# Moving the row statistics into the stages before them, a half-width last chunk in a routed feed-forward, and another order of VectorE's work in 64-wide attention

### What does this kernel compute?

```python
# x: (16, 256, 256); ctx: (16, 77, 256); gates tanh(g)
x = x + tanh(g_xattn[0]) * cross_attention_16x16(layernorm(x), ctx)      # stage 0
# stage 1: its own residual, causal attention, then top-2 of 8 experts
n = layernorm(x)
h = n + causal_attention(rmsnorm(n, g1))
HIDDEN = (int(2 * (4 * 256) / 3) + 63) // 64 * 64                        # 704
combine = top2_weights(softmax(rmsnorm(h, g2) @ w_router))
moe = sum_e combine[:, e] * ((silu(hn @ wg[e]) * (hn @ wu[e])) @ wd[e])   # hn = rmsnorm(h, g2)
x = x + tanh(g_ffn[0]) * (h + moe)
x = x + tanh(g_xattn[1]) * cross_attention_16x64(layernorm(x), ctx)      # stage 2
x = x + tanh(g_ffn[1]) * quantized_linear(layernorm(x))                  # stage 3
x = x + tanh(g_xattn[2]) * clipped_cross_attention_16x16(layernorm(x), ctx)  # stage 4
x = x + ...   # stage 5: experts choose 512 rows each, hidden 512
x = x + ...   # stage 6: 16x64 attention with shared keys, then a gated feed-forward
x = x + ...   # stage 7: scaled linear of layernorm(x)
```

### What does the change do?

1. The statistics of five places move. Where a stage ends and the next needs row statistics, VectorE now takes each batch's two tiles as soon as the batch is stored, inside the attention (or gated feed-forward) stage, and the 32 aggregations and GpSimd's powers stand at that stage's end. The blocks n1, n3, n5, n7 and that of h, and the block that adds h to x, are gone; the addition is done per batch in the causal attention.
2. The last chunk of the first routed feed-forward is a half: the 64 remaining gate columns and the 64 remaining up columns share one 128-column weight block, and the last down product contracts over 64 rows. Its steps are 39 instead of 40, and the split weights take 4352 instead of 4608 columns an expert.
3. In all three gated feed-forwards the rows are turned one unit earlier (-4 for -3), and gather and index move earlier too.
4. In attention with heads of 64, VectorE takes the maximum before the remainder of bank 6.

```diff
-PICK_STEPS = TOKENS * PICKED // STEP_ROWS + EXPERTS
+PICK_STEPS = TOKENS * PICKED // STEP_ROWS + EXPERTS - 1
...
+            if a.norm_next is not None:
+                pool.wait_ge(var_done, TILES)
+            if a.norm_next == "layer":
+                rstd_of_rows(nc, c, pool, pow_done, a.second)
+            elif a.norm_next == "rms":
+                rms_of_rows(nc, c, pool, pow_done)
...
+            def next_norm(b, s):
+                if a.norm_next is None:
+                    return
+                for what, _, at, steps in a.jobs:
+                    if what[:4] != "proj" or at + steps != s:
+                        continue
+                    first, n = (b.count(2, 0), 2) if what == "proj" else (b.count(2, int(what[4])), 1)
+                    dve.wait_ge(done[what], b.count(1, 1))
+                    if a.norm_next == "rms":
+                        x_rows, h_rows = (x[:, bass.ds(first, n), :] for x in (c.x, c.h))
+                        nc.vector.scalar_tensor_tensor(out=x_rows, in0=h_rows, scalar=c.gates[:, a.add_gate:a.add_gate + 1],
+                                                       in1=x_rows, op0=ALU.mult, op1=ALU.add).then_inc(added, 1)
+                    of = c.h if a.norm_next == "rms" else c.x
+                    for t in range(n):
+                        tile = b.count(2, t) if n == 2 else first
+                        nc.vector.bn_stats(c.stats[:, tile, :], of[:, tile, :]).then_inc(stat_done, 1)
...
             if wide:
-                over_steps(dve, nu, (early, maxima, late, normed_rows, divide, probs_lo))
+                over_steps(dve, nu, (maxima, early, late, normed_rows, divide, probs_lo, next_norm))
             else:
-                over_steps(dve, nu, (early, maxima, late, divide, normed_rows, probs_lo, clip_bounds))
+                over_steps(dve, nu, (early, maxima, late, divide, normed_rows, probs_lo, next_norm, clip_bounds))
+            if a.norm_next is not None:
+                dve.wait_ge(stat_done, TILES)
+                for t in range(TILES):
+                    nc.vector.bn_aggr(c.mv[:, t, :], c.stats[:, t, :]).then_inc(var_done, 1)
...
             def gather(b, s):
-                if s != -7:
+                if s != max(-10, -2 * nh):
...
-                for i, off in enumerate((gate_off, up_off)):
+                for i, off in enumerate((both_off - s * P,) if f.half and s == nh - 1 else (gate_off, up_off)):
                     for d in range(DC):
                         last = three_products(nc, c.bank[ring(b, s)][:, i * SEQ:(i + 1) * SEQ],
-                                              weight(b, d * 2 * hid + off + s * P, P),
+                                              weight(b, d * row + off + s * P, P),
...
                     last = three_products(nc, c.bank[4 + b.off % 2][:, t * DIM:(t + 1) * DIM],
-                                          [x[:, j, t * P:(t + 1) * P] for x in g[b.off % 2]],
-                                          weight(b, down_off + j * DIM, DIM), j == 0, j == nh - 1)
+                                          [x[lanes(j), j, t * P:(t + 1) * P] for x in g[b.off % 2]],
+                                          [x[lanes(j)] for x in weight(b, down_off + j * DIM, DIM)], j == 0, j == nh - 1)
...
             def turn(b, s):
-                if s != -3:
+                if s != -4:
...
             def rows(b, s):
-                if s != -4 or routed:
+                if s != -5 or routed:
...
             def index(b, s):
-                if s != -8 or not routed:
+                if s != max(-11, -2 * nh) or not routed:
...
+            def next_norm(b, s):
+                if s != nh + 3 or routed:
+                    return
+                dve.wait_ge(bank_free, b.count(1, 2))
+                for t in range(2):
+                    nc.vector.bn_stats(c.stats[:, b.count(2, t), :], c.x[:, b.count(2, t), :]).then_inc(stat_done, 1)
...
-                norm_stats(nc, c, "n1", second=2)
-                    norm_rows_of_h(nc, c, "m1n")
-                    add_h(nc, c, "m1a", 4)
-                norm_stats(nc, c, "n3")
-                norm_stats(nc, c, "n5")
-                norm_stats(nc, c, "n7")
```

More of the change, by code:

```diff
@@ L111, in over_steps @@
         body(At(i, 1, n))
-    for b in (n - 2, n - 1, n):
+    for b in range(n // 2 * 2 - 2, n + 1):
         body(At(None, b, n))
@@ L286, with __init__ @@
 class ExpertWeights:
-    def __init__(self, nc, ctx, tag, w_dram, hidden):
-        self.tag, self.w, self.cols, self.hidden = tag, w_dram, w_dram.shape[1] // EXPERTS, hidden
+    def __init__(self, nc, ctx, tag, w_dram, hidden, half=False):
+        self.tag, self.w, self.cols, self.hidden, self.half = tag, w_dram, w_dram.shape[1] // EXPERTS, hidden, half
         self.split = nc.dram_tensor(f"{tag}_split", (P, 2, w_dram.shape[1]), F16, kind="Internal").ap()
@@ L359, in stats_of_loads, with rstd_of_rows, col, rms_of_rows @@
         nc.vector.bn_stats(c.stats[:, t, :], c.x[:, t, :]).then_inc(stat_done, 1)
+def rstd_of_rows(nc, c, pool, pow_done, second=None):
+    def col(i):
+        return c.consts[:, i:i + 1].broadcast_to([P, TILES])
+    var = c.mv[:, :, 1]
+    out = c.rstd1 if second is not None else c.rstd
+    nc.gpsimd.tensor_tensor(c.tmp_a[:], var, col(0), ALU.add).then_inc(pow_done, 1)
+    pool.wait_ge(pow_done, 1)
+    nc.gpsimd.tensor_tensor(out[:], c.tmp_a[:], col(1), ALU.pow).then_inc(pow_done, 1)
+    if second is not None:
+        pool.wait_ge(pow_done, 2)
+        nc.gpsimd.tensor_tensor(c.tmp_a[:], out[:], out[:], ALU.mult).then_inc(pow_done, 1)
+        pool.wait_ge(pow_done, 3)
+        nc.gpsimd.tensor_tensor(c.tmp_a[:], c.tmp_a[:], var, ALU.mult).then_inc(pow_done, 1)
+        pool.wait_ge(pow_done, 4)
+        nc.gpsimd.tensor_tensor(c.tmp_a[:], c.tmp_a[:], col(second), ALU.add).then_inc(pow_done, 1)
+        pool.wait_ge(pow_done, 5)
+        nc.gpsimd.tensor_tensor(c.tmp_a[:], c.tmp_a[:], col(1), ALU.pow).then_inc(pow_done, 1)
+        pool.wait_ge(pow_done, 6)
+        nc.gpsimd.tensor_tensor(c.rstd[:], c.tmp_a[:], out[:], ALU.mult).then_inc(pow_done, 1)
+def rms_of_rows(nc, c, pool, pow_done):
+    def col(i):
+        return c.consts[:, i:i + 1].broadcast_to([P, TILES])
+    mean, var = c.mv[:, :, 0], c.mv[:, :, 1]
+    nc.gpsimd.tensor_tensor(c.tmp_a[:], mean, mean, ALU.mult).then_inc(pow_done, 1)
+    pool.wait_ge(pow_done, 1)
+    nc.gpsimd.tensor_tensor(c.tmp_a[:], c.tmp_a[:], var, ALU.add).then_inc(pow_done, 1)
+    pool.wait_ge(pow_done, 2)
+    nc.gpsimd.tensor_tensor(c.tmp_a[:], c.tmp_a[:], col(2), ALU.add).then_inc(pow_done, 1)
+    pool.wait_ge(pow_done, 3)
+    nc.gpsimd.tensor_tensor(c.rstd[:], c.tmp_a[:], col(1), ALU.pow).then_inc(pow_done, 1)
 def norm_stats(nc, c, tag, second=None, have_stats=False):
@@ L385, in _ @@
         def _(pool):
-            def col(i):
-                return c.consts[:, i:i + 1].broadcast_to([P, TILES])
             pool.wait_ge(var_done, TILES)
[L389 to L405, removed]
+            rstd_of_rows(nc, c, pool, pow_done, second)
 def three_products(nc, out, stationary, moving, first=True, last=True):
@@ L426, in __init__ @@
     def __init__(self, tag, kind, weights, gate=None, shared_kv=False, add_mask=None, clip_mask=None,
-                 affine=False, biased=False, store="x"):
+                 affine=False, biased=False, store="x", norm_next=None, second=None, add_gate=None):
+        self.norm_next, self.second, self.add_gate = norm_next, second, add_gate
         self.tag, self.kind, self.weights = tag, kind, weights
@@ L559, in attention @@
         rot_step, stack_hi, stack_lo = sem("rot_step"), sem("stack_hi"), sem("stack_lo")
+        added, stat_done, var_done, pow_done = sem("added"), sem("stat_done"), sem("var_done"), sem("pow_done")
         cm_landed, cm_step, cm_ready = [sem("cm_landed0"), sem("cm_landed1")], sem("cm_step"), sem("cm_ready")
@@ L1165, in _ @@
             if wide:
-                over_steps(dve, nu, (early, maxima, late, normed_rows, divide, probs_lo))
+                over_steps(dve, nu, (maxima, early, late, normed_rows, divide, probs_lo, next_norm))
             else:
-                over_steps(dve, nu, (maxima, early, late, divide, normed_rows, probs_lo, clip_bounds))
+                over_steps(dve, nu, (maxima, early, late, divide, normed_rows, probs_lo, next_norm, clip_bounds))
+            if a.norm_next is not None:
+                dve.wait_ge(stat_done, TILES)
+                for t in range(TILES):
+                    nc.vector.bn_aggr(c.mv[:, t, :], c.stats[:, t, :]).then_inc(var_done, 1)
 def quantized_linear(nc, c, tag, gate, next_weights):
@@ L1495, in __init__ @@
         self.norm_g, self.norm_b, self.experts, self.steps, self.dynamic = norm_g, norm_b, experts, steps, dynamic
+        self.half = experts is not None and experts.half
 def gated_ff(nc, c, f, next_weights=None, r=None):
@@ L1522, in gated_ff @@
```

(67 more changed lines are left out.)

### Where does the old version spend its time?

The page is one execution under the profiler, slowest core; times in us unless marked ns, Lnnn a source line. Parts: engine busy times, 40 slices in busy tenths (PEclk is TensorE's granted clock), DMA queues, the critical chain, the costliest instruction groups (busy, mean ns, idle before and its releaser), DMA issues. The chain is left out here.

```text
span 4081.0 us, 97777 instructions
## 1 busy us (share of the span) xinstructions
PE 3119.8 (76%) x35196; PEld 2533.6 (62%) x35196; DVE 2677.4 (66%) x6240; ACT 1882.9 (46%) x5146; POOL 1146.1 (28%) x1081
## 2 busy tenths in 40 slices
PE   4887699992399999399994289952286399998993
PEld 3665577771278888388883167741165377777882
DVE  4777578776755555477776878868743577674556
ACT  3776577771133433255662067741022256663330
POOL 6882433323144444583002000012043500000000
PEclk9998799995599999699997599975598699998998
DMA  3441000002177776341000000011065100000001
GB/s 109 145 145 47 2 1 0 0 1 96 73 211 228 228 227 191 104 136 57 0 0 15 0 7 4 3 58 51 33 180 143 56 5 0 0 1 4 0 0 44
DMA packets 149152, 265.74 MB, mean 65 GB/s; under 512 B 14414, under 2 KB 98190, under 8 KB 148990
## 3 DMA queue, kind: packets, MB, share of 16 engines
q1 hardware_dynamic: 123246, 221.12, 16.6%
q0 software_dynamic: 25744, 42.45, 5.0%
HBM read 195.89 MB, written 67.63 MB: 65 GB/s over the span
## 5 line engine op out<-in xcount | busy, mean ns | idle before, releaser
L897 ACT CAST a_pT_hi<-bank 77x512 f16<-77x512 f32 (+1 forms) x704 | 412.6, 586 | 462.2 <-PE bank L736 458.9
L908 ACT ACTIVATE a_exp<-bank,a_shift 128x77 f32<-128x77 f32 (+1 forms) x2048 | 554.5, 353 | 34.5 <-DVE a_shift L1019 31.1
L1049 DVE TENSOR_TENSOR a_pT_lo<-bank,a_pT_hi 77x512 f16<-77x512 f32 (+1 forms) x704 | 478.5, 680 | 38.6 <-ACT a_pT_hi L897 32.7
L1019 DVE TENSOR_REDUCE a_shift<-bank 128x4 f32<-128x308 f32 (+2 forms) x576 | 314.1, 545 | 259.4 <-PE bank L413 119.9
L736 PE MATMUL bank<-ident,a_exp 128*77 128x128 f32 (+1 forms) x2816 | 467.6, 290 | 0.0
L391 POOL TENSOR_TENSOR norm_tmp<-mean_var,consts 128x32 f32<-128x32 f32 x8 | 1.9, 235 | 1208.0 <-DVEq L370 1208.0
L411 PE MATMUL bank<-a_v_hi,a_pT_hi 77*128 77x17 f16 (+2 forms) x2816 | 302.1, 180 | 39.0 <-DVE a_pT_lo L1049 38.5
L736 PEld LDWEIGHTS bank<-ident,a_exp 128*77 128x77 f32 (+1 forms) x2816 | 310.1, 148 | 32.4 <-issue 0.2
L413 PE MATMUL bank<-a_v_hi,a_pT_lo 77*128 77x17 f16 (+2 forms) x2816 | 298.2, 179 | 0.0
L412 PE MATMUL bank<-a_v_lo,a_pT_hi 77*128 77x17 f16 (+2 forms) x2816 | 297.9, 179 | 0.0
L1695 ACT ACTIVATE m_silu<-bank 128x256 f32<-128x256 f32 x304 | 116.8, 384 | 386.4 <-PE bank L413 381.2
(11 more groups left out here) (437 smaller groups left out, 10256.2 us busy)
## 6 DMA issues: line engine op xcount, KB each, us to landing
h_resident<-l0e_split SPq DMA_DIRECT2D x20, 1536.0 KB, 6.9
weights<-l0e_split SPq DMA_DIRECT2D x20, 1536.0 KB, 6.5
w_stage<-in_w_l0e SPq DMA_DIRECT2D x72, 256.0 KB, 2.9
l0e_split<-expert_split SPq DMA_DIRECT2D x72, 256.0 KB, 2.5
h_resident<-l2e_split SPq DMA_DIRECT2D x16, 1024.0 KB, 5.4
h_resident<-l0e_split SPq DMA_DIRECT2D x20, 768.0 KB, 4.7
weights<-l0e_split SPq DMA_DIRECT2D x20, 768.0 KB, 4.7
w_stage<-in_w_l2e SPq DMA_DIRECT2D x48, 256.0 KB, 2.9
```

The source lines that it names most:

```text
L897: nc.scalar.copy(pt[u % 2][0][0:kw, :], c.bank[2 + u % 2][0:kw, :]).then_inc(p_hi, 1)
L908: last = nc.scalar.activation(e[s % 2][:, i * w:(i + 1) * w], src[:, i * w:(i + 1) * w], ACT.Exp, bias=shift[:, s % 2, i:i + 1], scale=1.0)
L1019: nc.vector.tensor_reduce(shift[:, u % 2, 0:nh], src, AX.X, ALU.max, negate=True).then_inc(top_done, 1)
L1049: nc.vector.tensor_tensor(pt[u % 2][1][0:kw, :], c.bank[2 + u % 2][0:kw, :], pt[u % 2][0][0:kw, :], ALU.subtract).then_inc(p_lo, 1)
```

### How fast was the old version?

| | us |
|---|---|
| median of 3 runs | 4082.85 |
| lowest and highest | 4076.45 and 4086.74 |
| profiled execution, its own time | 4082.77 |
| span of the profile | 4081.0 |
| TensorE busy in the span | 3119.8 (76%) |
| VectorE busy | 2677.4 (66%) |
| ScalarE busy | 1882.9 (46%) |
| GpSimd busy | 1146.1 (28%) |

### What happened to the run time?

The kernel now needs 1.6% more time.

The changed kernel took 4147.94 us (median of 3 runs, 4146.25 to 4155.11) where the kernel before took 4082.85 us: a ratio of 1.0161, 95% interval 1.0141 to 1.0182, so it is slower by 65 us. The forecast was 3993 us.

The account below looks back on a forecast made before the run. It took VectorE and GpSimd to bound the kernel between stages and TensorE the first routed feed-forward; 68 - 24 + 39 + 7 = 90 us faster gave 3993 us, range 3960 to 4030 us.

Parts of the forecast that it names:

- VectorE's new order gives 3 us: 64-wide attention stages, where TensorE idles 25 of 397 us: VectorE's changed order was taken as 3 us saved.
- strongest way to the other side: Attention: added VectorE work sits in the maximum-to-exponential ring, later bank 6 remainders delay TensorE; about 4090 us, slower given 0.02.
- 62 us come back: Attention, adverse case: all 62 us of VectorE work moved from between stages is exposed again.
- 4 us for the last batches: Stage ends: the last batch's statistics stay exposed, taken as 4 us.
- 50 us lost: Attention, adverse case: another 50 us lost as later remainders of bank 6 hold up TensorE in every batch.
- 39 us from the feed-forward: First routed feed-forward: 26 us from fewer matmuls over 39 steps plus 12.9 us from the step left out.
- the 7 us of the earlier turns and this order: Earlier gathers and turns taken as 4 us, VectorE's new order in the 64-wide stages as 3 us.
- The half chunk saves 0.68 us a step and the step left out 12.9 us, 39 us in all: First routed feed-forward: each step loses 6 of 112 matmuls, 26 us over 39 steps; one step fewer gives 12.9 us.
- Earlier gathers and turns give 4 us: Gated feed-forwards: turning and gathering rows earlier was taken as 4 us saved.
- 68 us leave the serial path and 24 us come back: Between stages: statistics 52.8, addition 9.1, boundaries 6.3 us leave; 20 us exposed inside stages and 4 us for last batches return.

### Why was the prediction wrong?

**The main cause.** The kernel became 65 us slower because VectorE now takes the maximum before the remainder of bank 6 (the low float16 half that TensorE's next job needs) in the two 64-wide attentions, and because TensorE's longest loop slipped to a place in the program where its instructions are fetched again in every pass. The order alone, put into the kernel before, took 4147.0 us against 4076.3 us (ratio 1.0188, 1.016 to 1.0215), 43 us in the one stage (504.2 to 547.4 us) and 16 us in the other (481.3 to 497.7 us). These two cover the 55 us by which its profiled execution, the fastest of its four, is longer than that of before; why the medians lie 71 us apart no trace shows. The place alone, 131 idle TensorE instructions put into the kernel before, took 4121.5 us against 4082.1 us; its profiled execution, 52 us longer than that of before, has 32 us of this in the attention (504.2 to 536.1 us) and 12 us in the added instructions' own time. In the changed kernel the first 64-wide attention falls from 577.5 to 540.9 us when the loop is moved so that nothing is fetched in it, and a kernel with the old order, the statistics inside and no fetching has 499.3 us: 36.6 us for fetching and 41.6 us for the order, less the 4.9 us by which 499.3 lies under the 504.2 us of before, make the 73.4 us of that stage.

**"VectorE's new order gives 3 us."** This was the step that failed worst. TensorE idles 25 us of 397 us there, and I took this as room for an order that gives the maxima sooner. The rows show what it moves instead: VectorE waited for scores 65.2 us in 32 places before and 177.3 us in 120 places with the order alone. An instruction whose input was ready already, the remainder, was put behind one that has to wait, and TensorE's own waits for that remainder grew from 10.4 to 25.6 us. The prediction had named later remainders that hold up TensorE as its strongest way to the other side, and gave slower a chance of 0.02. It put that way at about 4090 us, which its terms (62 us come back, 4 us for the last batches, 50 us lost, 39 us from the feed-forward) give only without the 7 us of the earlier turns and this order; the kernel became slower still.

**Nothing on the length and place of TensorE's program.** The forecast summed what instructions do, not where they stand. An odd number of steps adds one more unrolled step behind the loop of the first routed feed-forward, and the loop of the next attention, 1711 TensorE instructions long, came 131 instructions later: it begins at place 11179 of TensorE's program where it began at 11048. The Trainium skill, Runtime: NRT & Kernel Launch, section "Instruction fetch mechanics", says that TensorE's instruction memory holds 128 KiB, 2048 instructions, refilled in blocks of 16 KiB, and that a taken branch whose target isn't in the current window of two pages forces a fetch. The trace agrees in the size of the blocks and in that a loop can be fetched again, and differs in the window, as more than two blocks ran without a fetch: the 1711 instructions cover seven blocks of 256 in the kernel before, with no packet in the middle of the stage, and eight after, with 32 packets of 16 KB in 270 us of it. The number of blocks does not settle it alone. With the loop at place 11266 and 11271 (seven blocks) nothing was fetched in it, at 11048 (seven) nothing in one kernel and 9 packets in another, at 11306 (seven) 19 packets in two kernels, at 11179 and 11181 (eight) 45 packets. Where the edge lies, and why one place gave 0 and 9, stays open.

**"The half chunk saves 0.68 us a step and the step left out 12.9 us, 39 us in all."** The step left out gave its 13.2 us. The half chunk cost 13 us instead of saving 26: with six whole chunks and otherwise equal orders the feed-forward took 549.5 us against 562.7 us. TensorE's 106 matmuls a step ran at 8.1 to 8.2 a us where 112 ran at 8.86, so a step took about 13.05 us against 12.65 us. Two kinds of wait say where the saving went, though no run parts them. Four times a step TensorE's matmuls start 0.21 us apart, not 0.11 us, at a change between 128-row and 64-row weights, 0.4 us a step. And TensorE, sooner at the end of the step, waited 0.6 us a step for the split of the next rows with the rows turned as before; in the changed kernel, with the earlier turn, it waited as long (20.5 us in 390 us) for the remainder half of the hidden products instead. The Trainium skill, TensorEngine Tiling (Array Packing), section "Key Properties", says that changing the tiling mode drains TensorE; the 0.21 us at the changes agree.

**"Earlier gathers and turns give 4 us."** They cost about 10 us in the second routed feed-forward: its steps took 179.8, 180.4 and 180.0 us in three kernels with the earlier turn and 168.0 to 173.9 us in five without. The whole of that stage took about 13 us longer. In the first routed feed-forward they gave 2 us at most: with the half chunk it took 560.8 us in the changed kernel and 562.7 us with the turn as before. In the second one TensorE waits for gathered rows. The waits of the kernel before and of the changed one over 200 us of it:

```profile
PE bank L1680 <- DMA m_rows<-m_rows_to_gather,m_from_rows: 30.1, 9, 4.6
```

```profile
PE bank L1743 <- DMA m_rows<-m_rows_to_gather,m_from_rows: 44.5, 7, 7.2
```

Its turn moved a unit forward and its gather only a unit too, so the earlier turn did not find its rows any readier. Why the waits grew is argued, not shown: no run moved turn and gather apart.

**"68 us leave the serial path and 24 us come back."** The direction was right. Between the stages 60 us went. Three attentions took up the work and grew: over the kernels with and without merged statistics by mean 14 us (343.0 to 357.4), 10 us (502.0 to 512.3) and 14 us (362.6 to 376.7), 39 us where I had 24; the first of them spreads over 20 us between kernels with the same code for it, so its share is rough. The gated feed-forward (282.3 and 282.2 us) and the first 64-wide attention with the old order hid theirs wholly. In the clipped attention VectorE was busy 290 of 350 us, and its 32 statistics, 10.5 us between stages, came back as 14 us. The merge alone was thus worth about 21 us. The kernel with the merge, the 39 steps and everything else as before measured 21 us below the kernel before (4054.8 against 4076.3 us, ratio 0.9953, 0.9935 to 0.997), and 31 us below in its profiled execution, where 21 and 13 would make 34 us; the difference between the two isn't explained.

### What carries over to other kernels?

Before moving an instruction forward in an engine's order, read what it will wait for and what stands behind it: here the ready one belonged ahead of the one that must wait. This holds for the 64-wide attentions; those with heads of 16 take the maximum first in both kernels, and no run turned theirs round. Count the instructions of the longest TensorE loop: at 1711 of them, a change ahead of the loop cost 32 to 37 us of a 500 us stage, and packets of the instruction queue in the middle of a loop give it away. Price a half-height matmul by the gaps at its borders and by who feeds the next ones, not by the matmuls saved.

### What did the hardware show beyond the expected?

- A loop of 1711 TensorE instructions ran with no fetch at some places in the program and with 45 more packets of 16 KB at others: 499 to 504 us against 536 us in stages with the same order of work. With only the place moved, TensorE's waits without a releaser reached 3.6 us against 0.8 us. In the changed kernel the packets come in groups of nine, a group every 73 us from 1819 us on, which is once a pass.
- Behind a wait of 2.95 us the changed kernel's granted clock was 0.50 (1.2 GHz) from 2042 to 2046 us, and 128x256 products at 2046 us took 0.42 us; from 2048 us on it was 1.00 (2.4 GHz) and they took 0.27 us. The mean granted clock of the stage was 0.96 and 0.95 with 45 packets, 0.97 to 0.99 with none or up to 19.
- 131 semaphore increments on TensorE lengthened the block they stand in by 12.1 us, 90 by 5.4 us: an estimate from the two is 0.16 us each in that range, once the idle time they stand in is used up.
